# Order of the key gather on GpSimd in a paged-attention step

### Which function is being tuned?

```python
q, k, v = (x @ Wq.T, x @ Wk.T, x @ Wv.T)         # x: 8 batches of 128 rows x 512
q, k = rope(rmsnorm(q)), rope(rmsnorm(k))        # 32 query heads, 8 key heads, 128 wide
k_all = concat(k_cache[block_table], k)          # 512 cached keys + 128 new ones
v_all = concat(v_cache[block_table], v)
o = softmax(mask(q @ k_all.T / sqrt(128))) @ v_all
x = x + ffn(o @ Wo.T)                            # gated, the lower half of silu dropped
x = x + int4_linear(adapter[ids](x))
```

### Which lines change?

The call that gathers the cached keys of step s + 3 moves from behind the value gather to the end of GpSimd's step, behind `split_v` and `norms`. The first step of the loop (`first_step`) and the gathers ahead of it keep their order.

```diff
@@ -594,14 +594,13 @@
                         b1, b2, b3 = (b + 1) % B, (b + 2) % B, (b + 3) % B
                         if live(s + 2):
                             gather_v(s + 2, b2)
-                        if live(s + 3):
-                            gather_k(s + 3, b3, g + (b + 3) // B)
                         if s < 4:
                             table(s // 2, 2, s % 2)
                         if live(s + 1):
                             split_v(s + 1, b1)
                         if live(s + 3):
                             norms(s + 3, b3)
+                            gather_k(s + 3, b3, g + (b + 3) // B)
```

### Where does the old version spend its time?

How to read it: one execution, slowest core, us unless ns; L and a number is a source line. 1 busy time by engine, 2 the same in 40 slices (tenths; PEclk the granted TensorE clock), 3 DMA queues, 4 the chain that set the end, 5 groups by cost and what they waited for, 6 DMA issues and landing times.

```text
span 1372.6 us, 23448 instructions
## 1 busy us (share of the span) xinstructions
PE 1356.7 (99%) x8015; PEld 1182.3 (86%) x8015; DVE 1204.1 (88%) x2624; ACT 871.6 (64%) x2224; POOL 785.0 (57%) x813
## 2 busy tenths in 40 slices
PE   8899999999999999999999999999999999999998
PEld 6788888888888888888888888888888888888888
DVE  8999898989898989898989898989899987987783
ACT  7777676767676767676767676767777662222221
POOL 7876766676667666766676667666766510111111
PEclk9999999999999999999999999999999999999999
DMA  6111221111112111211111112112121321111212
GB/s 215 48 53 41 59 55 47 43 59 55 47 43 59 54 47 43 58 55 47 43 59 53 49 42 59 55 47 70 49 72 32 110 96 45 47 47 49 76 40 77
DMA packets 34034, 80.46 MB, mean 59 GB/s; under 512 B 10258, under 2 KB 11538, under 8 KB 32498
## 3 DMA queue, kind: packets, MB, share of 16 engines
q1 hardware_dynamic: 17522, 45.29, 10.5%
q0 software_dynamic: 16384, 33.59, 8.4%
HBM read 76.74 MB, written 2.10 MB: 57 GB/s over the span
## 4 chain that ended last, share of the span: by engine, by line
PE 91%; DVE 5%; ACT 2%; issue 1%; POOL 1%; DMA 0%; DVEq 0%; ACTq 0%
PE proj_ps L111 10%; PE proj_ps L113 10%; PE proj_ps L112 10%; PE turn_ps L770 10%; PE score_ps L113 5%; PE score_ps L112 5%; PE score_ps L111 5%; PE value_ps L111 5%; PE value_ps L112 5%; PE value_ps L113 5%; PE gu_ps L111 3%; PE gu_ps L113 3%; PE gu_ps L112 3%; PE out_ps L1035 2%; PE turn_ps L732 2%; PE turn_ps L739 2%
## 5 line engine op out<-in xcount | busy, mean ns | idle before, releaser
L1286 ACT ACTIVATE probs<-probs,shift,rstd 128x640 f32<-128x640 f32 x256 | 234.4, 917 | 123.3 <-DVE shift L1730 122.2
L561 POOL DMA_INDIRECT kg<-kc,idx x256 | 260.1, 1016 | 83.9 <-issue 78.0
L571 POOL DMA_INDIRECT vg<-vc,idx x256 | 260.0, 1016 | 70.7 <-issue 70.7
L1766 DVE TENSOR_TENSOR pt_lo<-turn_ps,pt_hi 128x512 fp32r<-128x512 f32 x320 | 217.4, 685 | 45.2 <-ACT pt_hi L1292 44.8
L1292 ACT ACTIVATE pt_hi<-turn_ps 128x512 fp32r<-128x512 f32 x320 | 187.5, 593 | 90.6 <-PE turn_ps L770 89.3
L1741 DVE CUSTOM_DVE_ANT_0 probs<-score_ps,mask 128x640 f32<-128x640 f32 x256 | 206.8, 822 | 11.9 <-PE score_ps L113 10.1
L579 POOL TENSOR_TENSOR v_lo<-vg,v_hi 128x512 fp32r<-128x512 f32 x64 | 89.1, 1392 | 207.7 <-ACT v_hi L1257 207.7
L770 PE MATMUL turn_ps<-cst,probs 128*128 128x128 f32 x1280 | 191.5, 272 | 0.7 <-DVE qt_lo L1718 0.7
L111 PE MATMUL proj_ps<-w_hi,xt_parts 128*128 128x512 f32 x496 | 188.9, 381 | 0.0
L770 PEld LDWEIGHTS turn_ps<-cst,probs 128*128 128x128 f32 x1280 | 157.2, 141 | 26.9 <-DVE probs L1759 1.0
L113 PE MATMUL proj_ps<-w_hi,xt_parts 128*128 128x512 f32 x496 | 168.1, 339 | 0.0
(11 more groups left out here) (255 smaller groups left out, 3283.4 us busy)
## 6 DMA issues: line engine op xcount, KB each, us to landing
w_raw<-wqkv SPq DMA_DIRECT2D x28, 384.0 KB, 3.2
wo_raw<-wo SPq DMA_DIRECT2D x32, 256.0 KB, 3.0
wa_sb<-wa SPq DMA_DIRECT2D x7, 1024.0 KB, 4.9
kg<-kc,idx POOLq DMA_INDIRECT x256, 2.6
vg<-vc,idx POOLq DMA_INDIRECT x256
wg_raw<-wg SPq DMA_DIRECT2D x2, 1376.0 KB, 6.1
wu_raw<-wu SPq DMA_DIRECT2D x1, 2752.0 KB, 9.6
wd_raw<-wd SPq DMA_DIRECT2D x1, 2560.0 KB, 12.8
```

The source lines that it names most:

```text
L561: pool.indirect_dma_start(kg[:, b % 2, c, :], None, kc, bass.IndirectOffsetOnAxis(ap=idx[:, s // B % 2, b * NC + c:b * NC + c + 1], axis=0))\
L571: pool.indirect_dma_start(vg[:, b % 2, c, :], None, vc, bass.IndirectOffsetOnAxis(ap=idx[:, s // B % 2, b * NC + c:b * NC + c + 1], axis=0))\
L1286: act.activation(row, row, ACT.Exp, bias=shift[:, h:h + 1], scale=rstd[:, b % 2, h:h + 1], accum_out=sums[:, h:h + 1])\
L1766: dve.tensor_tensor(pt_lo[:, at, :], turn_ps[1 - j % 2][:, :], pt_hi[:, at, :].bitcast(F32), ALU.subtract).then_inc(p_lo_done[j], 1)
```

### How fast was the old version?

| | before |
|---|---|
| median of 3 runs | 1374.05 us (1373.82 to 1374.1) |
| span of the profiled execution | 1372.6 us |
| TensorE (PE) busy | 1356.7 us, 99% |
| VectorE (DVE) busy | 1204.1 us, 88% |
| ScalarE (ACT) busy | 871.6 us, 64% |
| GpSimd (POOL) busy | 785.0 us, 57% |
| granted TensorE clock | 9 tenths or more in each of the 40 slices |
| chain that ended last | PE 91%, DVE 5%, ACT 2%, issue 1%, POOL 1% |
| key and value gathers on POOL | 256 each, 1016 ns mean |

### Faster or slower?

New time over old: 1.0076, so slower.

The kernel with the change takes 1384.66 us (median of 4 runs, 1383.53 to 1385.69) against 1374.0 us before: ratio 1.0076, 95% interval 1.0064 to 1.0088. It is 10.7 us slower. The profiled execution after is one of 1383.96 us, with a span of 1382.1 us.

What follows compares the result with a forecast made beforehand. The prediction took TensorE, 99% busy, to bound the attention, with no idle time to absorb late keys. Stalls in two tight steps of each head, about 0.6 us times seven heads, gave 4 us: 1378 us, range 1374 to 1386.

Steps and rivals of the forecast that it cites:

- TensorE bounds, and only the landing of the gathers matters: Attention: TensorE is 99% busy at 17.2 us a step; GpSimd has slack, so only when its gathers land counts.
- Plain steps: Steps without weight split or index update: keys land at 579.9, transposes come at 580.9, 1 us to spare, no cost.
- Steps behind a weight split: One step per head, after ScalarE splits the next weights: keys land at 546.6, wanted about then, a stall near 0.2 us.
- Steps behind an index update: One step after the split case: keys land at 563.9, wanted at 563.6; 0.3 us lost, 0.5 where an issue is slow.
- The later values: Value gathers, now about 5 us later: about 1 us to spare before ScalarE reads them, costing nothing of note.
- Seven heads times about 0.6 us give 4 us: 1378 us.: Sum over seven heads of the stalls in the two tighter steps of each, giving the forecast time.
- steps that the forecast had named as tight: Two steps of each head: one where ScalarE also splits the next weights, and the next, where the index update comes first.
- Landings toward 3.6 us in many steps: Key gathers landing that late would eat the spare microsecond of plain steps and give some 10 us; no separate chance given.

### Why was the prediction right in direction and place, and short in size?

The main cause of the slowdown, shown by experiment: the change takes from the key gathers their lead of nearly a step (the time by which they were issued earlier than needed), and TensorE waits for the late ones at the transposes of the keys. With the new order kept but the keys of one step further on gathered at that place, so that they are early again, the kernel takes 1374.37 us against 1374.57 us for the kernel before, timed beside it (ratio 0.9999, interval 0.9989 to 1.0008); with the change it takes 1384.66 us. The kernel was forecast at 1378 us, within 1374 to 1386. So 4 us more were forecast, and 10.7 us more were measured.

- **TensorE bounds, and only the landing of the gathers matters.** Right. GpSimd's busy time did not change (785 and 783 us), and the loss sits between key transposes: the profiled spans differ by 9.5 us, and from step 3 to step 63 the distances from one step's key transposes to the next add up to 9.54 us more.
- **Plain steps have 1 us to spare and cost nothing.** Right. Most of them lie within 0.04 us of before. When one of the four value gathers was put ahead of the keys (1.25 us less lead), most plain steps lost 0.2 to 0.5 us each and the kernel took 1409.8 us.
- **Steps behind a weight split (ScalarE splitting the next weights) lose 0.2 us each.** Right in six of seven: 0.15 to 0.27 us. The seventh, step 55, lost 4.03 us.
- **Steps behind an index update lose 0.3 to 0.5 us each.** Too much: 0.00 to 0.16 us in five of seven. There the transposes start 2.63 to 2.78 us after the last issue, so the 2.6 us from issue to landing was just met. That the step before had been delayed a little already would explain it; it is not shown. The other two, steps 40 and 56, lost 1.73 and 1.60 us, for other reasons (below).
- **The later values have about 1 us to spare and cost nothing of note.** The cost is right, by the run at 1374.37 us, which gathers them just as late. The spare time is not: values gathered in one step are read by ScalarE in the next. In the changed kernel the last value gather of a step is issued at 946.05 us, say, and read at 972.58 us; from step 4 on the shortest such distance is 19.5 us (24.7 before). If values land in 2.6 us as keys do, that leaves some 17 us.
- **"Seven heads times about 0.6 us give 4 us: 1378 us."** This step failed. The regular part measured 1.24 us (six split steps) and 0.25 us (five update steps) in the profiled execution, less than forecast. The sum took every landing at the median of 2.6 us and every set of four issues at 3.85 us, as if lead were needed for the typical gather alone. The greater part, 7.4 of 9.5 us, came from two exceptions, both at steps that the forecast had named as tight. One key gather landed 6.6 us after its issue, since a 1376 KB weight load started beside it: 4.0 us of idle TensorE, and 1.6 us more because the granted clock then was half for most of 967 to 971 us. With that load held back by a step alone the changed kernel took 1379.08 us, 5.6 us less; the same edit in the kernel before changed nothing (1374.21 us). The other exception is a pause of 1.9 us between two issues on GpSimd, which stands in the traces before and after: 1.7 us lost at step 40. With one value gather put ahead of the keys GpSimd did not pause there, and that step, whose keys had no lead either, lost 0.01 us. The kernel before has the pause and the lead, and its step 40 lasts 17.15 us, as its others do.
- **Landings toward 3.6 us in many steps as the way to 10 us more.** The size came true, not the way: one gather far beyond 3.6 us and one late issue. That the range, drawn up to 1386, held the result is in this part luck. The weight load's issue was in the program in plain sight, at the step where it struck. And the 3.6 us was the longest landing from 200 us on; the first 20 us of the same trace, where 256 to 1536 KB loads run beside the key gathers, had landings of 4.7 to 6.3 us.

The four runs of the changed kernel differ by 2.2 us from each other; no trace here shows which steps make that spread. The cause of GpSimd's pause was not found, and no run was made to remove it; that its 1.7 us go with it is read from the step that lost nothing where it was absent.

### What carries over to other kernels?

A buffer filled a step ahead pays nothing in the median step; it is insurance for the rare one. So before lead is given away, do not ask only whether the median landing fits, but list what else starts transfers in each step (bulk loads above all), look up the longest landings of the whole trace, and list which pauses the issuing engine already has in the trace, hidden by the lead. If a transfer must move behind other work, move what it fetches one step further on too: that cost nothing here, once the first step did its urgent work first.

### What did the runs show of the hardware?

- A 64 KB indirect gather beside a 1376 KB load landed 6.6 us after its issue, against 2.6 us in the median. The 16 DMA engines were busy throughout 963 to 964 us, at 429 GB/s. The key gathers of the first 20 us, beside loads of 256 to 1536 KB, took 4.7 to 6.3 us.
- One idle stretch of TensorE of 4 us cost 1.6 us beyond itself: the granted clock was half for most of 967 to 971 us and back at full at 971 us. With one value gather put ahead of the keys, an idle stretch of 4.3 us cost 2.4 us beyond itself: there the granted clock was 0.85 from 986 to 987 us and 0.50 from 987 to 988 us, before TensorE resumed at 988.5 us, and full again from 994 us. At step 40 of the changed kernel TensorE lost 1.7 us, and the clock stayed at 1.00 from 699 to 708 us.
- GpSimd pauses for 1.9 us between the same two gather issues of step 40 in both kernels, and also with the weight load held back in either (four traces), at places 12 us apart in time (685.2 and 696.9 us in the two kernels). With the keys a step further ahead, or one value gather put first, the pause is absent from that step. So it comes again with the same program and goes with small changes of its order, and is not tied to a moment; the cause is open.
